# Later sampled sums in a 5x5 neighbourhood filter, and earlier expert products in the sums over edges

### What is the reference?

```python
# layer 1, convolution: a filter over the 5x5 neighbourhood of each place, 128 channels
h = conv1x1(x, W1, b1)
f2u = unfold_neighbors(h, 2, 1)                     # 25 shifted copies
corr = jnp.sum(h[:, :, None] * f2u, axis=1) / jnp.sqrt(128.0)
attn = jax.nn.softmax(corr, axis=1)
sample = jnp.sum(attn[:, None] * f2u, axis=2)
gate = jax.nn.sigmoid(jax.nn.relu(conv1x1(h, W2, b2)))
x = x + conv1x1(gate * sample, Wout, bout)

# layer 1, graph attention that routes to four experts (h here is x_flat @ W_gat)
e = jax.nn.leaky_relu(a_src[src] + a_dst[dst], negative_slope=0.2)
ee = jnp.exp(e - jax.ops.segment_max(e, dst, num_segments=M)[dst])
denom = jax.ops.segment_sum(ee, dst, num_segments=M)
agg = jax.ops.segment_sum(h[src] * (ee / (denom[dst] + 1e-16))[:, :, None], dst, num_segments=M)
# scores from agg pick two of four experts; each expert:
hh = jax.nn.gelu(x @ W1[ei] + b1[ei], approximate=False)
out = out + g[..., None] * (hh @ W2[ei] + b2[ei])
```

### What was edited?

In the filter, TensorE's program for half H runs the transposes of H and then the sample products of H - 1, where it ran those of H; the transposed weights get a second buffer for this. The output products of chunk n - 1 move from the end of the step of half 0 of chunk n to the end of the step of half 1. The programs of VectorE and ScalarE keep their order, but for the buffer that the copy writes. In the edge sums, TensorE's first expert products come in front of the zeros that open the sums, and in the first turn ScalarE answers the first four places of expert work in front of its exponential.

```diff
-        aT = m.sb("weightsT", [P, 2, 3, P])
+        aT = m.sb("weightsT", [P, 2, 2, 3, P])
@@ conv_out_stage, tensor
+            def sample(H):
+                n, half = H // 2, H % 2
+                pe.wait_ge(aT_ready, H + 2)
+                if half == 0:
+                    pe.wait_ge(att_ready, n + 1)
+                for j in range(2):
+                    for q in range(3):
+                        mm = nc.tensor.matmul(s_ps[:, 2 * half + j], hT[:, 2 * H + j + q], aT[:, half, j, q], start=q == 0,
+                                              stop=q == 2, skip_group_check=True)
+                if half == 1:
+                    mm.then_inc(s_ready, 1)
+
             def step(n, half):
                 H = 2 * n + half
                 if H + 2 < 2 * NCH:
@@
                         mm = nc.tensor.transpose(t_ps[:, j, q * P:(q + 1) * P], an[:, j, q * P:(q + 1) * P], ident[:])
                 mm.then_inc(t_ready, 1)
-                pe.wait_ge(aT_ready, H + 2)
-                if half == 0:
-                    pe.wait_ge(att_ready, n + 1)
-                for j in range(2):
-                    for q in range(3):
-                        mm = nc.tensor.matmul(s_ps[:, 2 * half + j], hT[:, 2 * H + j + q], aT[:, j, q], start=q == 0,
-                                              stop=q == 2, skip_group_check=True)
-                if half == 1:
-                    mm.then_inc(s_ready, 1)
-                if half == 0 and n > 0:
+                if H:
+                    sample(H - 1)
+                if half == 1 and n > 0:
                     out(n - 1)
@@
             pipeline(step)
+            sample(2 * NCH - 1)
             out(NCH - 1)
@@ conv_out_stage, scalar
-                nc.scalar.activation(aT[:].rearrange("p j q c -> p j (q c)"), t_ps[:, :, 0:3 * P], ACT.Copy)\
+                nc.scalar.activation(aT[:, half].rearrange("p j q c -> p j (q c)"), t_ps[:, :, 0:3 * P], ACT.Copy)\
@@ edge_sum_stage, tensor
-            pe.wait_ge(ready, 2)
-            for h in range(2):
-                mm = nc.tensor.matmul(s_ps[:, h, 0:HALF], zero[:, 0:P], zero[:], start=True, stop=False, skip_group_check=True)
-            mm.then_inc(opened, 1)
-            pe.wait_ge(opened, 2)
+            def open_sums():
+                pe.wait_ge(ready, 2)
+                for h in range(2):
+                    mm = nc.tensor.matmul(s_ps[:, h, 0:HALF], zero[:, 0:P], zero[:], start=True, stop=False, skip_group_check=True)
+                mm.then_inc(opened, 1)
+                pe.wait_ge(opened, 2)
@@
-            def edges(n, run, i, at, places):
+            def edges(n, run, i, at, places, first=False):
                 for p in range(AHEAD):
                     products(run, i, at + p, places)
+                if first:
+                    open_sums()
@@ edge_sum_stage, scalar
-            def edges(n, b, before, run, i, at, places):
+            def edges(n, b, before, run, i, at, places, ahead=0):
+                def answers(first, last):
+                    for p in range(first, last):
+                        for k in run.share(at + p, places):
+                            run.answer(act, k, i)
+
+                answers(0, ahead)
                 act.wait_ge(x_ready, n + 2)
                 act.wait_ge(msg_ready, before + 1)
                 nc.scalar.activation(ee[:, b], z[:], ACT.Exp).then_inc(e_ready, 1)
-                for p in range(len(PLACES)):
-                    for k in run.share(at + p, places):
-                        run.answer(act, k, i)
+                answers(ahead, len(PLACES))
```

More of the change, by code:

```diff
@@ L2286, in _ @@
             for n in range(2 * SURE):
-                edges(n, sure, None, len(PLACES) * n, 2 * SURE * PLACES)
+                edges(n, sure, None, len(PLACES) * n, 2 * SURE * PLACES, first=n == 0)
             with pe.Fori(SURE, turns) as i:
@@ L2302, in edges @@
                 nc.scalar.activation(ee[:, b], z[:], ACT.Exp).then_inc(e_ready, 1)
-                for p in range(len(PLACES)):
-                    for k in run.share(at + p, places):
-                        run.answer(act, k, i)
+                answers(ahead, len(PLACES))
             for n in range(2 * SURE):
-                edges(n, n % 2, n // 2 * 2, sure, None, len(PLACES) * n, 2 * SURE * PLACES)
+                edges(n, n % 2, n // 2 * 2, sure, None, len(PLACES) * n, 2 * SURE * PLACES, ahead=AHEAD if n == 0 else 0)
             with act.Fori(SURE, turns) as i:
```

### Where does the old version spend its time?

The page is one execution under the profiler, slowest core; times in us unless marked ns, Lnnn a source line. Parts: engine busy times, 40 slices in busy tenths (PEclk is TensorE's granted clock), DMA queues, the critical chain, the costliest instruction groups (busy, mean ns, idle before and its releaser), DMA issues. The chain is left out here.

```text
span 2757.3 us, 38775 instructions
## 1 busy us (share of the span) xinstructions
PE 2503.9 (91%) x14444; PEld 1215.9 (44%) x14444; DVE 1849.6 (67%) x3073; ACT 1388.6 (50%) x1575; POOL 260.6 (9%) x248
## 2 busy tenths in 40 slices
PE   7996999999999999999885999788884997999998
PEld 4771222222222222222252555364553775666666
DVE  2554888888888888888647999464653664434663
ACT  1335999999999999999501111103311121223211
POOL 2220000000000000000020000032024112522000
PEclk8998999999999999999997999898987999999999
DMA  2213000000110000000103110000021000000000
GB/s 67 69 46 100 9 9 8 9 9 9 34 45 9 9 9 9 9 9 1 62 0 108 46 46 15 1 1 1 1 70 10 2 2 5 3 2 3 8 23 31
DMA packets 55105, 62.40 MB, mean 23 GB/s; under 512 B 19234, under 2 KB 45090, under 8 KB 54434
## 3 DMA queue, kind: packets, MB, share of 16 engines
q1 hardware_dynamic: 50594, 59.23, 6.8%
q0 software_dynamic: 4352, 1.06, 0.8%
HBM read 42.99 MB, written 17.27 MB: 22 GB/s over the span
## 5 line engine op out<-in xcount | busy, mean ns | idle before, releaser
L645 ACT ACTIVATE program_residual<-attention_s_ps,attention_neg_bound 128x1024 f32<-128x1024 f32 x684 | 712.2, 1116 | 37.7 <-PE attention_s_ps L563 20.6
L563 PE MATMUL attention_s_ps<-attention_q_stack,k_stacks 128*128 128x512 f16 x2048 | 521.3, 383 | 32.0 <-DMA attention_q_stack<-qk_scratch 23.6
L563 PEld LDWEIGHTS attention_s_ps<-attention_q_stack,k_stacks 128*128 128x128 f16 x2048 | 158.6, 98 | 514.6 <-ACT program_residual L645 242.5
L645 ACT ACTIVATE attention_probs<-attention_s_ps,attention_neg_bound 128x1024 f32<-128x1024 f32 x340 | 356.6, 1115 | 18.4 <-PE attention_s_ps L563 9.7
L575 PE MATMUL attention_o_ps<-program_residual,v_all 128*32 128x512 f32 x2736 | 329.0, 598 | 0.0
L669 DVE TENSOR_TENSOR attention_quad_sums<-attention_half_sums 128x1024 f32<-128x1024 f32 x256 | 313.6, 1225 | 8.8
L662 DVE TENSOR_TENSOR attention_half_sums<-program_residual 128x1024 f32<-128x1024 f32 x172 | 204.5, 1220 | 50.4 <-ACT program_residual L645 50.4
L662 DVE TENSOR_TENSOR attention_half_sums<-attention_probs,program_residual 128x1024 f32<-128x1024 f32 x172 | 204.5, 1219 | 42.8 <-ACT program_residual L645 42.8
L662 DVE TENSOR_TENSOR attention_half_sums<-program_residual,attention_probs 128x1024 f32<-128x1024 f32 x168 | 199.7, 1219 | 42.1 <-ACT attention_probs L645 42.1
L575 PE MATMUL attention_o_ps<-attention_probs,v_all 128*32 128x512 f32 x1360 | 163.5, 598 | 0.0
L2581 PE MATMUL dense_hidden_ps<-graph_normed,experts_w_sb 128*128 128x512 f32 x320 | 152.5, 602 | 10.1 <-ACT dense_hidden L2607 8.8
(11 more groups left out here) (447 smaller groups left out, 3232.2 us busy)
## 6 DMA issues: line engine op xcount, KB each, us to landing
k_stacks<-qk_scratch SPq DMA_DIRECT2D x64, 128.0 KB, 3.0
attention_q_stack<-qk_scratch SPq DMA_DIRECT2D x64, 128.0 KB, 3.1
expert_raw<-in_edges SPq DMA_DIRECT2D x16, 512.0 KB, 4.9
qkv_x_in<-in_x SPq DMA_DIRECT2D x8, 512.0 KB, 3.9
qk_scratch<-qkv_k_parts SPq DMA_DIRECT2D x32, 128.0 KB, 2.0
program_residual<-in_x SPq DMA_DIRECT2D x1, 4096.0 KB, 13.3
keys_scratch<-expert_key_chunk SPq DMA_DIRECT2D x8, 512.0 KB, 3.0
experts_w_sb<-in_ew SPq DMA_DIRECT2D x2, 2048.0 KB
```

The costliest lines, as they stand in the source:

```text
L563: mm = nc.tensor.matmul(s_ps[:, n % AHEAD, i], kst[:, j, t * P:(t + 1) * P], qst[:, G % 2, j], start=True, stop=True)
L645: nc.scalar.activation(slot(n), s_ps[:, n % AHEAD], ACT.Exp, bias=nbias[:, h:h + 1], scale=1.0 / (QS * KS)).then_inc(exp_done, 1)
```

### How long did it take before?

| | us |
|---|---|
| three runs | 2764.61, 2774.12, 2755.90 (median 2764.61) |
| the profiled execution's own time | 2759.16 |
| its span in the profile | 2757.3 |
| PE busy in the span | 2503.9 (91%) |
| DVE busy | 1849.6 (67%) |
| ACT busy | 1388.6 (50%) |
| filter stage, 1936 to 1956 us of the span | PE busy 16.40 of 20, DVE 15.21, ACT 8.34, granted clock 1.00 |
| edge sums, 2336 to 2344 us | PE busy 0.45 of 8, granted clock 0.77 |
| edge sums, 2370 to 2516 us | PE busy 144.78 of 146, granted clock 1.00 |

### Did it help?

The kernel now needs 0.74% more time.

The changed kernel takes 2786.01 us (median of 8 runs, 2775.62 to 2798.67) against 2763.41 us for the kernel before (8 runs on the same chip): ratio 1.0074, 95% interval 1.0051 to 1.0097. It is slower: the medians lie 22.6 us apart (0.82%; the recorded ratio is not the quotient of the medians), where 31 us were forecast.

A forecast was written before the change was run, and what follows sets the result against it. The prediction took the filter to be bound by a loop between TensorE and VectorE. A filter loss of 34 us less 3 us saved in the edge sums gave 2764.6 + 31 = about 2796 us, range 2780 to 2819.

The forecast's parts named there:

- both hand-overs: Filter: VectorE waits for TensorE's late sample ahead of "gated", 2.55 us, and late output products ahead of the add, 4.5 us.
- the filter's term: Filter: VectorE's loop per chunk grows from 10.8 to 15.3 us, 4.5 us more in each of seven chunks.
- The wait ahead of "gated": Filter, VectorE: 0.96 us of weight load and transposes plus 1.60 of sample, about 2.55 us.
- the one ahead of the add: Filter, VectorE: 0.96 us of weight load and transposes, 1.60 of sample and 1.88 of output products, about 4.5 us.
- a weight load: Filter, TensorE: a first weight load of about 0.14 us ahead of 0.82 us of transposes.
- a possible few us: Filter: more idle time could lower the granted clock and add a few us, outside the sum.
- The filter's loss: Filter: 32 us over seven chunks plus about 2 at the last sample, 34 us in the sum.
- the edge sums' saving: Edge sums: the third hidden product, 3.56 us, moves into TensorE's idle time of 7.55 us, saving about 3 us.
- slower by over 1%: Whole kernel: outcome given a chance of 0.62.
- within 1%: Whole kernel: outcome given a chance of 0.35.

### Why was the prediction right, and where its terms were off?

**The main cause.** In the filter, TensorE's sample products and output products were moved half a chunk later and VectorE's order was not, so VectorE stood waiting for the two. Its waits in the stage grew from 25.2 to 52.3 us, and the stage from 99.9 to 125.4 us. The kernel grew from 2763.4 to 2786.0 us (ratio 1.0074, interval 1.0051 to 1.0097). With VectorE's "gated" and add moved by the same half chunk, and TensorE's order left as the change has it, the stage took 83.0 us and the kernel 2747.4 us against 2758.0 before on the same chip (ratio 0.9943, 0.9917 to 0.997).

**Which part costs.** The prediction put both hand-overs in the loss, waits of 2.55 us for "gated" and 4.5 for the add in each chunk. That is right as an account of VectorE's time, but the two parts of TensorE's move are not alike. With the output products put back and the samples left late, the stage took 95.5 us, 4.4 less than before. With the output products moved and the samples put back, it took 132.1 us. So the place of the output products makes the loss: 30 us by putting them back in the changed kernel (125.4 to 95.5), 32 us by moving them alone (99.9 to 132.1). A lower clock is in these figures of the stage. Chunks at a granted clock of 1.00 show the orders alone: 10.78 us before, 14.14 with only the output products moved, 10.33 with only the samples late, 14.45 with both, and 8.55 with VectorE's order moved as well. The late samples thus save 0.45 us a chunk with the output products in their old place and cost 0.31 in their new one; that the stage of the whole change is still 6.7 us shorter than the one with the output products alone moved lies in the latter's chunks of 15.1 and 16.6 us, which ran at a lower clock. Whether that order brings the lower clock about stays open. The prediction never said this, since it summed the loop without asking what either move does alone.

**How the loop works.** VectorE issues, in fixed order: weights of a second half, the add, the next scores. The scores free the gram's one buffer and lead to the next weights. With the output products behind the transposes and the sample, the add stood 4.03 us after the weights were made, and in that time VectorE did nothing for the next half. The next gram then waited for the scores: 2.42 us of idle time on TensorE per chunk. In the chunk's other half it waited 1.70 us, behind "gated". So both engines sat idle by turns in each chunk, which fits a serial loop. The Trainium skill, "TensorE: Matmul & The Clock Gate", section "Architectural detail: the array is 16× 32×32, not 1× 128×128", calls the queues of ScalarE and VectorE strict FIFO. The trace agrees: VectorE began a wait of 4.03 us for the output products at 1951.84 us of the span, the next gram had ended at 1951.44, and its scores still came only behind the add, at 1957.19.

**The size of the filter's term.** The prediction gave a chunk 15.3 us after the change; it measured 14.45, against 10.78 before. The step that was off is reading the durations of rows as steps of a chain. The wait ahead of "gated" was forecast at 2.55 us and measured 2.31; the one ahead of the add was forecast at 4.5 and measured 4.03. Where TensorE had no idle time, a group started about 0.16 us before the row of the last one ended: transposes started at 1945.89 and the sample 0.71 us later, where the row of the transposes reads 0.88. The transposes started 0.06 us behind the end of the weights, where 0.14 had been counted for a weight load. The other 0.2 us of the chunk is the same error in VectorE's own rows: the scores start 0.61 us behind the start of "gated", whose row reads 0.69, and 1.33 behind that of the add, whose row reads 1.41. The Trainium skill, "Perfetto Trace Analysis", section "Tensor Engine Instruction (MATMUL, LD_WEIGHTS)", says that the ends of TensorE's rows are modelled from the instruction's size and not observed. That suits the 0.16 us seen here on TensorE: starts are what to subtract. The lower clock added time now and then: one chunk took 15.4 us, and in it the gram behind 2.42 us of idle time took 2.34 us instead of 1.64 and the transposes 1.50 instead of 0.88 (granted clock 0.88 from 1971 to 1985 us), and the clock was 0.73 from 2014 to 2033 us, in the last chunk. The prediction named the clock as a possible few us beside its sum; in that one chunk it cost 1.0. Over the stage, 34 us were forecast (4.5 in each of seven chunks and 2 at the end) and 25.5 measured: 2.0 up to the first add, 19.3 over the five steady steps to the sixth (3.66 each, and the 1.0 of the clock), and 4.2 behind it, the clock's share in that last part not being separated.

**The edge sums.** The prediction saved 3 us by moving a hidden product into idle time, and 0.6 us came in the changed kernel's profile (190.34 to 189.71 us), 0.5 to 1.9 over the five profiles of kernels with this part of the change; put alone into the kernel before, it saved 1.7 (188.7 us). Two errors. The product was priced at 3.56 us, its time at half clock just behind the idle time, and not at the 1.88 us that it takes at full clock. And the idle time did not go away: VectorE has the first column's rows ready 14.9 us behind the fill of the zeros in both kernels, and TensorE now waits 6.97 us for them right in front of the sums. The half clock that had fallen on the hidden product fell on the first column (2.47 us against 1.24) and on eight expert products (3.38 against 1.89), 2.7 us in all. Before, it cost 3.56 - 1.88 = 1.7 us there. So 1.9 us of work left the path and 1.0 us was given back, which leaves 0.9, near the 0.6 measured. Counted by starts from the fill of the zeros it comes out whole: the first sums began at 15.05 us instead of 18.36, so some 3 us did come, and the half clock took 2.7 of them back. The Trainium skill, "TensorE: Matmul & The Clock Gate", section "What's actually happening", states that "the default state is throttled, and activity releases the throttle." The trace agrees: the granted clock was 0.50 from 2374 to 2377 us, right behind the idle time, and the same products ran at full speed a few us on.

**The sum.** Forecast were 34 - 3 = 31 us. By the profiles it was 25.5 - 0.6 = 24.9 us, and by the medians 22.6. The filter's loss was forecast 8.5 us too high and the edge sums' saving 2.4 us too high, so the two errors cancelled in part, and the sum came nearer than its terms by that luck. The likelier of the outcomes named, slower by over 1% (0.62), did not come; within 1% (0.35) did.

### What carries over to other kernels?

When one engine's work is moved a step later in a loop across engines, look at every engine that waits for it in its own fixed order and move those instructions by the same step: here the same move on TensorE cost 25.5 us of stage time without it and saved 16.9 with it (kernel 0.74% slower and 0.57% faster, by the recorded ratios). Price the parts of such a move one by one, since one of them (the late samples, 0.45 us a chunk saved by themselves) can be good while its neighbour (the output products) is the loss, and compare chunks at the same granted clock. To cost a chain on TensorE subtract starts from starts, and price work that moves out of a slow stretch at full clock where the idle time ahead of it stays: here the half clock fell on what came next.

### What did the runs show that was not expected?

- The same idle time of 2.42 us per chunk was followed by products at full clock in some chunks and not in others: the gram behind it took 1.64 us in most chunks of the changed kernel and 2.34 in one. With the output products alone moved it took 3.09 us in one chunk, and the granted clock was 0.81 and 0.79 in two stretches of 15 us, so that a chunk took 14.1 or 16.6 us with the same program. This is part of why that stage came out 13 us above the expectation. Why the clock fell behind some of these idle times and not behind others, these runs don't settle.
- The filter had more to give than its rows of before let one expect: with both orders moved a chunk took 8.55 us, against 10.78, and TensorE was busy in 43.0 of 43 us (1931 to 1974).
